# Spectral mixing on one core: weights contiguous per mode, spectrum data in groups of eight modes

**Profiler page.** How to read it: one execution, slowest core, us unless ns; L and a number is a source line. 1 busy time by engine, 2 the same in 40 slices (tenths; PEclk the granted TensorE clock), 3 DMA queues, 4 the chain that set the end, 5 groups by cost and what they waited for, 6 DMA issues and landing times.

```text
span 5474.2 us, 128479 instructions
## 1 busy us (share of the span) xinstructions
PE 5040.9 (92%) x51573; PEld 3600.8 (66%) x51573; DVE 2052.3 (37%) x2953; ACT 1968.0 (36%) x2017; POOL 527.6 (10%) x172
## 2 busy tenths in 40 slices
PE   4799999999799899999699999999699999997877
PEld 2277677777577677777577677777577555554853
DVE  2033333333223444444333333333233333333547
ACT  0254232333244233333254333333254555554320
POOL 0143000000044000000143000000143000000000
PEclk6599899999899999999799999999799999998778
DMA  4664476667663788878754788888763333333320
GB/s 89 172 173 132 126 161 140 157 161 160 160 197 124 200 234 234 231 231 232 185 173 132 212 231 231 233 232 232 195 173 131 110 116 113 110 115 69 72 53 8
DMA packets 751612, 881.23 MB, mean 161 GB/s; under 512 B 391395, under 2 KB 592355, under 8 KB 742731
## 3 DMA queue, kind: packets, MB, share of 16 engines
q1 hardware_dynamic: 751499, 879.63, 59.0%
HBM read 428.67 MB, written 348.05 MB: 142 GB/s over the span
## 4 chain that ended last, share of the span: by engine, by line
PE 86%; DVE 3%; DMA 3%; SPq 3%; issue 2%; ACT 1%; POOL 0%; POOLq 0%; DVEq 0%; ACTq 0%
PE ps L945 18%; PE ps L739 12%; PE ps L807 10%; PE ps L801 7%; PE ps L840 7%; PE ps L822 7%; PE ps L828 6%; PE ps L777 5%; PE ps L847 4%; PE ps L795 3%; PE ps L927 2%; PE ps L855 2%; SPq L609 2%; DMA wst<-w_modes 1%; PE ps L1014 1%
## 5 line engine op out<-in xcount | busy, mean ns | idle before, releaser
L945 PE MATMUL ps<-ws,xs 128*128 128x128 f32 x4096 | 986.1, 414 | 90.7 <-POOL xs L1674 90.7
L945 PEld LDWEIGHTS ps<-ws,xs 128*128 128x128 f32 x4096 | 839.9, 209 | 284.4 <-issue 191.9
L1522 ACT ACTIVATE hh<-ps,mom 128x1024 f32<-128x1024 f32 x512 | 596.2, 1202 | 550.0 <-PE ps L807 550.0
L807 PEld LDWEIGHTS ps<-con,gt 64*128 64x128 f32 x8192 | 509.3, 191 | 417.3 <-issue 390.1
L1132 DVE COPY d<-ps 128x512 f32<-128x512 f32 x392 | 268.9, 686 | 1109.9 <-PE ps L828 854.6
L1505 ACT COPY d<-ps 128x1024 f32<-128x1024 f32 x98 | 185.9, 1897 | 1295.0 <-PE ps L840 1295.0
L807 PE MATMUL ps<-con,gt 64*128 64x128 f32 x8192 | 609.0, 289 | 0.0
L828 PEld LDWEIGHTS ps<-ht 128*64 128x64 f32 x12288 | 424.9, 138 | 221.7 <-issue 221.7
L840 PE MATMUL ps<-con,d1t 128*128 128x64 f32 x3136 | 387.5, 284 | 89.5 <-DMA d1t<-d 89.1
L840 PEld LDWEIGHTS ps<-con,d1t 128*128 128x128 f32 x3136 | 373.8, 199 | 98.1 <-issue 91.1
L828 PE MATMUL ps<-ht 128*64 128x64 f32 x12288 | 423.9, 222 | 0.0
(11 more groups left out here) (183 smaller groups left out, 5184.0 us busy)
## 6 DMA issues: line engine op xcount, KB each, us to landing
h_d<-hh SPq DMA_DIRECT2D x384, 512.0 KB, 6.3
hp<-h_d SPq DMA_DIRECT2D x384, 512.0 KB, 4.8
d1t<-d SPq DMA_DIRECT2D x1568, 64.0 KB
xst<-a_d SPq DMA_DIRECT2D x64, 1024.0 KB, 12.5
wst<-w_modes SPq DMA_DIRECT2D x32, 2048.0 KB, 19.0
m_d<-mo SPq DMA_DIRECT2D x64, 1024.0 KB, 5.8
mt<-m_d SPq DMA_DIRECT2D x128, 512.0 KB, 4.9
a_d<-d SPq DMA_DIRECT2D x384, 128.0 KB, 3.5
```

The source lines that it names most:

```text
L807: mm = pe.matmul(o[:, t * 512 + i * P:t * 512 + (i + 1) * P], gt[r, (4 * k + i) * P:(4 * k + i + 1) * P], ew_m[r, :], start=False, stop=(i ...
L945: mm = pe.matmul(ps[slot][:, m * P:(m + 1) * P], x[:, k, m], w[:, k, m], start=True, stop=True)
L1522: act.activation(hh[:, cols], o[:, :], ACT.Gelu, bias=shift_v, scale=scale_v).then_inc(freed[slot], 1)
```

**Starting point.**

| what | value |
|---|---|
| time, median of 3 | 5461.94 us |
| profiled execution | 5476.03 us, span 5474.2 us |
| PE busy | 5040.9 us (92%) |
| PEld busy | 3600.8 us (66%) |
| DVE busy | 2052.3 us (37%) |
| ACT busy | 1968.0 us (36%) |
| POOL busy | 527.6 us (10%) |

**Reference program.**

```python
for l in range(LAYERS):                      # 4 layers
    xf = jnp.fft.rfft2(h)
    top = jnp.einsum('bixy,ioxy->boxy', xf[:, :, :M1, :M2], w1)
    bot = jnp.einsum('bixy,ioxy->boxy', xf[:, :, -M1:, :M2], w2)
    of = of.at[:, :, :M1, :M2].set(top)
    of = of.at[:, :, -M1:, :M2].set(bot)
    y = jnp.fft.irfft2(of, ...) + pointwise(h)
    h = gelu(batch_norm(y))
```

**Change tried.** The moving weights of one mode become contiguous in `ws` (before: eight modes interleaved, so that a mode's elements are eight elements apart). The stationary data take the interleaved layout in groups of eight modes instead (before: contiguous per mode). POOL now only copies the weights, reading single elements 64 apart. The copy of x into the rows C to P moves from POOL to DVE, and its semaphore goes.

```diff
         def laid_x(tile, h):
 
-            return tile.rearrange("p (m h b) -> p h m b", h=2, b=B)[:, h]
+            return tile.rearrange("p (k h b m) -> p k h b m", k=4, h=2, b=B)[:, :, h]
+
+        def lay_w(tile, half):
+
+            return tile.rearrange("p (o m) -> p m o", m=MODES)[:, half * 32:(half + 1) * 32]
 
         def laid_w(tile, which):
 
-            return tile.rearrange("p (k u o m) -> p k u o m", k=4, u=2, o=C)[:, :, which]
+            return tile.rearrange("p (m u o) -> p u m o", u=2, o=C)[:, which]
...
-                    x = xs2[at].rearrange("p (k m n) -> p k m n", k=4, m=8)
-                    w = ws[at].rearrange("p (k n m) -> p k m n", k=4, m=8)
+                    x = xs2[at].rearrange("p (k n m) -> p k m n", k=4, m=8)
+                    w = ws[at].rearrange("p (k m n) -> p k m n", k=4, m=8)
...
-                    src = pwm[0:C, 0:C].unsqueeze(1).unsqueeze(3).to_broadcast([C, 4, C, 8])
+                    src = pwm[0:C, 0:C].unsqueeze(1).to_broadcast([C, 32, C])
                     dve.tensor_scalar(laid_w(ws[at], 1)[0:C], src, 2.0, None, ALU.mult).then_inc(pw_spread, 1)
...
-                    dve.tensor_copy(laid_x(xs2[half % 2], 0), lay_x(xst[half // 2 % 2], half % 2)).then_inc(x0_laid, 1)
+                    src = lay(xst[half // 2 % 2], half % 2)
+                    dve.tensor_copy(laid_x(xs2[half % 2], 0), src)
+                    dve.tensor_copy(laid_x(xs2[half % 2], 1)[C:P], src[0:C]).then_inc(x0_laid, 1)
...
-                    act.mul(laid_x(xs2[half % 2], 1)[0:C], lay_x(xst[c % 2], half % 2)[C:P], -1.0).then_inc(x1_laid, 1)
+                    to, src = laid_x(xs2[half % 2], 1), lay(xst[c % 2], half % 2)
+                    act.mul(to[0:C], src[C:P], -1.0).then_inc(x1_laid, 1)
...
-                    pool.tensor_copy(laid_w(ws[half % 2], 0), lay(wst[c % 2], half % 2)).then_inc(w_laid, 1)
-                    pool.wait_ge(w_laid, l * HALVES + half + 1)
-                    pool.tensor_copy(laid_x(xs2[half % 2], 1)[C:P], lay_x(xst[c % 2], half % 2)[0:C])\
-                        .then_inc(x2_laid, 1)
-                    pool.wait_ge(x2_laid, l * HALVES + half + 1)
+                    pool.tensor_copy(laid_w(ws[half % 2], 0), lay_w(wst[c % 2], half % 2)).then_inc(w_laid, 1)
```

More of the change, by code:

```diff
@@ L343, in build @@
         x1_laid = sem("x1_laid")
-        x2_laid = sem("x2_laid")
         w_laid = sem("w_laid")
@@ L373, in lay @@
                 .rearrange("p n (h m) -> p h n m", m=8)
-        def lay_x(tile, half):
-            return tile.rearrange("p (b m) -> p m b", m=MODES)[:, half * 32:(half + 1) * 32]
         def laid_x(tile, h):
-            return tile.rearrange("p (m h b) -> p h m b", h=2, b=B)[:, h]
+            return tile.rearrange("p (k h b m) -> p k h b m", k=4, h=2, b=B)[:, :, h]
+        def lay_w(tile, half):
+            return tile.rearrange("p (o m) -> p m o", m=MODES)[:, half * 32:(half + 1) * 32]
         def laid_w(tile, which):
-            return tile.rearrange("p (k u o m) -> p k u o m", k=4, u=2, o=C)[:, :, which]
+            return tile.rearrange("p (m u o) -> p u m o", u=2, o=C)[:, which]
         def pass_base(l):
@@ L647, in run_mix @@
                     if c + 2 < CH:
-                        for laid in (x0_laid, x1_laid, x2_laid, w_laid):
+                        for laid in (x0_laid, x1_laid, w_laid):
                             sp.wait_ge(laid, l * HALVES + 2 * (c + 1))
@@ L1669, in run_mix @@
                         pool.wait_ge(filled[g % 3], block_fills(l, g))
-                    if half % 2 == 0:
-                        pool.wait_ge(x1_in[c % 2], 2 * 16 * (l * (CH // 2) + c // 2 + 1))
-                    pool.tensor_copy(laid_w(ws[half % 2], 0), lay(wst[c % 2], half % 2)).then_inc(w_laid, 1)
-                    pool.wait_ge(w_laid, l * HALVES + half + 1)
-                    pool.tensor_copy(laid_x(xs2[half % 2], 1)[C:P], lay_x(xst[c % 2], half % 2)[0:C])\
-                        .then_inc(x2_laid, 1)
-                    pool.wait_ge(x2_laid, l * HALVES + half + 1)
+                    pool.tensor_copy(laid_w(ws[half % 2], 0), lay_w(wst[c % 2], half % 2)).then_inc(w_laid, 1)
             for l in range(LAYERS):
```

**Predicted.** TensorE's back-to-back instructions were taken to bound the mixing stages. With the pace unchanged and 9 us saved at stage heads, 5462 - 9 = 5453 us, leaned to 5450 us; range 5110 to 5560 us.

**Effect.** About level: a run takes 0.28% more time than it did.

The changed kernel took 5483.41 us (median of 6 runs, 5471.32 to 5491.34) against 5467.26 us for the kernel before, run beside it (median of 6). The ratio is 1.0028, 95% interval 1.0016 to 1.0041: slower, by 9 to 22 us.

A forecast was written before the change was run, and what follows sets the result against it.

The forecast's parts named there:

- What bounds the stage: Four mixing stages: TensorE runs 4096 instructions back to back, 241 ns each, the cost being the moving weights' eight-element step.
- Nothing won by changing sides: Mixing matmuls: a stepped stationary load pays as the stepped stream does, so the pace stays 241 ns; held likeliest.
- leaned "a little" towards faster: Whole kernel: the sum of 5453 us was set to 5450 us, leaning to a faster pace; chance of faster 0.43.
- The one-sentence case for slower: Mixing matmuls: stepped load 241 ns plus about 20 ns switching, 4096 times, adds 82 us: 5535 us; chance of slower 0.33.
- The head of each stage: Before each mixing stage's first matmul: POOL loses its second copy, saving 2.2 us, four times: 9 us; called certain.
- The added copy on DVE does not end last: Mixing stages: DVE gains one copy per half, ACT loses nothing, and neither ends last at 17 us per half.
- What a cheap stepped load would have brought: Mixing stages: if stepped loads cost nothing, pace some 130 ns, transfers and copies limit, about 90 us per stage go: 5100 us.
- POOL pays for the gather: Stage heads: POOL's weight copy, now reading single elements, should cost about 3.6 us, like its second copy, against 2.19 us.

**Why the prediction was wrong.**

**The main cause.** The change moved a step of eight elements (32 bytes) from TensorE's moving operand to its stationary one, and a stepped load paces the pair a little more slowly than a stepped stream: 246.1 against 240.7 ns per instruction (TensorE's busy time on the products over their 4096 instructions: 1008.1 and 986.1 us). Over 4096 instructions that is 22.0 us more, against 8.8 us won at the heads of the four mixing stages. The kernel took 5483.41 us against 5467.26 us, ratio 1.0028 (1.0016 to 1.0041), where 5450 us was forecast. That lies inside the wide range given, 5110 to 5560 us, but on the other side of the kernel before.

**What bounds the stage: right.** The prediction said that TensorE runs these instructions back to back and that their 241 ns come from the stepped read. With both operands contiguous the spacing was 121.6 ns and the kernel took 5068.03 us, ratio 0.926.

**Nothing won by changing sides: right in kind, wrong in size, and this is the step that failed.** The prediction put the pace after the change at the same 241 ns, a difference of zero that no row showed, and leaned "a little" towards faster, by 3 us and without a reason. It was 5.4 ns more, worth +22 us. The load showed it: mean 335 ns against 209 ns before. The copies that run beside the products have no part in it: 32 of them take 7.88 us in the changed kernel both with copies beside them and without, and 7.71 us in the kernel before, again in both cases. With the third copy back on POOL the spacing stayed at 246.1 ns. The one-sentence case for slower, a stepped load plus some 20 ns of switching, gave 82 us, about four times too much. What would have helped is the multiplier: with 4096 instructions, 4 ns of pace are 16 us, 0.3% of the kernel, so "the same pace" carried no information on the sign. The four layouts give, in ns of spacing (busy time over count):

| | weights contiguous | weights stepped |
|---|---|---|
| stationary contiguous | 121.6 | 240.7 |
| stationary stepped | 246.1 | 250.6 |

The first stepped operand costs 119 to 125 ns, the second 4.5 to 10 ns. Why the load's way is 5 ns longer than the stream's is not shown by any run; it stays open.

**The head of each stage: right.** 2.2 us each, 9 us in all, were forecast from POOL losing its second copy. In the first stage the path from POOL's first copy to the first matmul shrank from 6.21 to 3.95 us, in the others by 1.6 to 2.3 us; TensorE's idle time before the products fell by 8.8 us over the four. With that copy given back to POOL alone, the idle time rose by 7.2 us again.

**The added copy on DVE does not end last: right.** It grew to a mean of 4.5 us beside POOL, but the products of one half of a chunk, beside which it runs, last 17.6 us. With the copy back on POOL the spacing was 246.1 ns all the same.

**What a cheap stepped load would have brought: about right, for another reason.** The prediction gave 5100 us for a pace of some 130 ns, about 90 us per stage. With both operands contiguous 400 us went, 100 per stage. The limit forecast there was transfers and copies; inside a stage it was ACT's copy of x (4.3 us), behind which finished blocks waited to be taken out, and copies waited for transfers only at the heads of the four stages. In the changed kernel that copy takes 1.9 us and would have held less; no run has a cheap load together with it.

**The clock.** Two stretches of the kernel before: a window at the head of the first stage (window, length, then busy us (count) for PE, PEld, DVE, ACT and POOL, granted clock, DMA share, GB/s), and 32 of the products later, where the granted clock is 1.00 (start, duration).

```profile
266.10:270.10 4.00, 3.99 (x17) 4.00 (x18) 0.00 (x0) 0.00 (x0) 3.94 (x2) 0.50 0.94 262
```

```profile
308.21 7.71 PE L945 MATMUL ps<-ws,xs 128*128 128x128 f32 x32
```

The same two stretches with both operands contiguous:

```profile
267.50:270.20 2.70, 2.69 (x12) 2.70 (x13) 0.00 (x0) 0.00 (x0) 2.70 (x1) 0.50 0.94 346
```

```profile
350.35 3.78 PE ps L949 x32
```

At a granted clock of 0.50 (1.2 GHz, after TensorE had sat idle for over 22 us) the stepped instructions come 17 in 3.99 us, 235 ns apart; at 1.00 (2.4 GHz) 32 take 7.71 us, 241 ns each. Contiguous ones go from 12 in 2.69 us, 224 ns, to 32 in 3.78 us, 118 ns. The higher clock almost halves the contiguous spacing and leaves the stepped one where it was. So the step costs next to nothing at 0.50 and a factor of two at 1.00, and what the stepped read waits for does not follow the granted clock. The Trainium skill (SBUF — State Buffer, "Door 1: The DMA port swizzle") says that SBUF is read in lines of 16 bytes and that each access to a new line pays, so that float32 can step over four elements at most for free. The step here is 32 bytes, so by that rule every element is on a line of its own, and the traces agree in kind: 241 to 251 ns against 122 ns. No run tried a step of two or four.

**What to carry to other kernels.**

Where a float32 matmul's spacing is twice what as many contiguous columns take elsewhere in the same trace, look at the layout of both operands before anything else, and count them together: with a step of 32 bytes the first stepped operand cost nearly all (119 to 125 of 129 ns), so making one of two contiguous wins next to nothing, and trading one for the other nothing. Only with both contiguous did the pace fall, and then a slower POOL copy (3.6 us for 1.9 us) was worth its price. When a term of the sum is "unchanged" but is multiplied by thousands, say how many nanoseconds the bound for "no change" allows before calling the sign.

**What the runs showed that was not expected.**

**A stepped load is recorded like a contiguous one at half clock.** With both operands contiguous a load takes 333 ns where the granted clock is 0.50, and 194 ns in the mean of the whole run. In the changed kernel it takes 335 ns, at a granted clock of 1.00 (median of the stretch from 300 to 400 us). The load's row also tells which side has the step: with the step on the moving side alone its mean is 209 ns. The matmul's own mean does not tell, as it rises from 281 ns to 414 ns with the step on the moving side and to 405 ns with it on the stationary side. Only the spacing compares the two.

**DVE and POOL took turns.** The copies for one half in the changed kernel, timeline of DVE and POOL:

```profile
281.73 1.23 DVE L1231 COPY xs<-xst 128x2048 f32<-128x2048 f32 x1 [1.95 <-PE ps L944]
```

```profile
281.76 4.88 POOL L1672 COPY ws<-wst 128x2048 f32<-128x2048 f32 x1 [11.17 <-PE ps L944]
```

```profile
282.97 4.75 DVE L1232 COPY xs<-xst 64x2048 f32<-64x2048 f32 x1
```

Alone, the two DVE copies take 1.2 us each and POOL's 3.62 us. Here POOL's copy takes 4.88 us, about its own 3.6 plus DVE's 1.2; DVE's second copy starts at 282.97, and ends at 287.72, 1.1 us after POOL's end at 286.64: it waited for POOL and then ran. The Trainium skill (SBUF — State Buffer, "SBUF: two separate sides") calls the port pair that the two share an exclusive lock, held for a whole instruction, against a DVE instruction that works in a two-port mode; this trace agrees. Copies that read runs of eight elements are what made DVE quick: its copy of 128x2048 took a mean of 1.23 us, against 2.52 us when it gathered single elements 64 apart.

**POOL pays for the gather.** Alone, POOL's weight copy took 1.89 us in the groups and 3.62 us with single elements 64 apart, as the prediction had it from the neighbouring copy's 3.59 us. The 2.19 us that it had for the grouped copy is that of the very first one, which starts at 259.90 us while a DVE copy runs until 260.33 us; the next one, with no DVE copy beside it, took 1.89 us.
